# First loads of each stage split over two queues, more raw weight buffers, constants made in the first stage

## What was changed

- The two short stages are gone. GpSimd makes the constants at the beginning of `at0`, and SyncE loads the bias columns there.
- `at0` and `at1`: SyncE loads the context first, then two of the four pieces of Wk, then x; ScalarE's queue issues the other two pieces ahead of its other loads.
- `ff0` and `ff1`: the ring of raw weight buffers is 4 in `ff0` (in the memory of the layer norm's `z`) and 8 in `ff1`; ScalarE's queue issues the first four pieces; the pieces come in the order in which TensorE takes them; the first up tile waits for x one feature tile at a time.
- `qkv`: the last chunk of v is stored in four parts, each as soon as it is made.
- `sa`: the first q goes ahead of all else on ScalarE's queue beside the first k on SyncE's, and the rest is dealt out over both; the last chunk's reciprocal, scaling and store are done in two halves.

```diff
@@ stage_ff
-        w = Weights(st, [piece for j in range(FT) for piece in (w1[j], w2[j])])
         ln = LnTail(st, c, norm[0], norm[1], norm[2]) if norm else None
+        up_turn = [0, 1] + [2 * j - 2 for j in range(2, FT)]
+        down_turn = [2 * j + 3 for j in range(FT - 2)] + [2 * FT - 2, 2 * FT - 1]
+        pieces = [None] * (2 * FT)
+        for j in range(FT):
+            pieces[up_turn[j]] = w1[j]
+            pieces[down_turn[j]] = w2[j]
+        w = Weights(st, pieces, ring=8, raw=ln.z if ln else None)
...
                 x.sp_load(sp, 0)
-                w.sp_load(sp)
+                w.sp_load(sp, 4)
...
+                w.sp_load(act, 0, 4)
                 for k in range(4):
                     w.hi_piece(act, act.copy, k)
...
                 def up_tile(n, j):
-                    if j == 0:
+                    if j == 0 and not_first(n):
                         x.pe_ready(pe, n)
                     if isinstance(n, int) and n == 0:
-                        wait(pe, w.lo_made, 2 * j + 1)
+                        pe.wait_ge(w.lo_made, up_turn[j] + 1)
                     wait(pe, gelu_done, n * FT + j - 1)
                     for kt in range(KT):
+                        if j == 0 and not not_first(n):
+                            pe.wait_ge(x.lo_made, kt + 3)
...
                     if isinstance(n, int) and n == 0:
-                        wait(pe, w.lo_made, 2 * j + 2)
+                        pe.wait_ge(w.lo_made, down_turn[j] + 1)
@@ stage_qkv, last chunk
+                    for t in range(TT):
+                        sp.wait_ge(v_done, n * TT + t + 1)
+                        sp.dma_start(v_out[:, n * TT + t, :], v[:, t, :]).then_inc(v_stored, 16)
@@ stage_self, SyncE
                 for part, kind in K_PARTS:
                     load_first_k(sp, 0, part, kind)
-                load_q(sp, 0)
+                load_q(sp, 1)
                 put_row(0)
-                for q in range(2, NQ):
-                    for part, kind in K_PARTS:
-                        load_first_k(sp, q, part, kind)
-                    load_q(sp, q)
-                    load_v(sp, 0, slice(q * TT, q * TT + TT))
+                for part, kind in K_PARTS:
+                    load_first_k(sp, 3, part, kind)
+                load_q(sp, 3)
+                load_v(sp, 0, slice(2 * TT, 4 * TT))
@@ stage_self, ScalarE
-                load_v(act, 0, slice(0, TT))
+                load_q(act, 0)
                 for part, kind in K_PARTS:
                     load_first_k(act, 1, part, kind)
-                load_q(act, 1)
+                load_v(act, 0, slice(0, TT))
                 load_v(act, 0, slice(TT, 2 * TT))
+                for part, kind in K_PARTS:
+                    load_first_k(act, 2, part, kind)
+                load_q(act, 2)
@@ stage_self, VectorE, last chunk (GpSimd's scaling and the store likewise)
-                dve.reciprocal(total[:, n % 2, :], total[:, n % 2, :]).then_inc(inverse_done, 1)
+                for half in range(2):
+                    cols = slice(half * CH // 2, (half + 1) * CH // 2)
+                    dve.reciprocal(total[:, n % 2, cols], total[:, n % 2, cols]).then_inc(inverse_done, 1)
@@ stage_attend, SyncE
-                load_x(0)
                 sp.dma_start(ctx_sb[:, :, :], ctx_t).then_inc(ctx_loaded, 16)
-                for kt in range(KT):
+                for kt in range(2):
                     sp.dma_start(wk_sb[:, kt, :], wk[kt]).then_inc(ctx_loaded, 16)
-                for m in range(1, XR):
+                if first:
+                    sp.dma_start(c["cols"][:, :], first).then_inc(cols_loaded, 16)
+                for m in range(XR):
                     load_x(m)
@@ stage_attend, ScalarE
+                for kt in range(2, KT):
+                    act.dma_start(wk_sb[:, kt, :], wk[kt]).then_inc(ctx_loaded, 16)
@@ build
-        build_constants(nc, ctx, c)
-        load_columns(nc, ctx, d, c)
```

More of the change, by code:

```diff
@@ L101, in close @@
         self.nc.all_engine_barrier()
[L106 to L130, removed]
 class LnTail:
@@ L316, in halves @@
         return self.hi[:, k, cols], self.lo[:, k, cols]
[L319 to L331, removed]
 def stage_ff(nc, tag, c, x_t, residual, w1, w2, b1, b2_row, y_out, norm=None):
@@ L449, in body @@
                         x.make_both(dve, n + 1, 0)
+                    if not not_first(n):
+                        dve.wait_ge(w.lo_made, 2 * FT)
                     wait(dve, down_done, n * FT + FT)
@@ L462, in up_tile @@
                 def up_tile(n, j):
-                    if j == 0:
+                    if j == 0 and not_first(n):
                         x.pe_ready(pe, n)
                     if isinstance(n, int) and n == 0:
-                        wait(pe, w.lo_made, 2 * j + 1)
+                        pe.wait_ge(w.lo_made, up_turn[j] + 1)
                     wait(pe, gelu_done, n * FT + j - 1)
                     for kt in range(KT):
-                        last = mm3(pe, up[:, j % 2, :], *w.halves(2 * j, slice(kt * P, kt * P + P)),
+                        if j == 0 and not not_first(n):
+                            pe.wait_ge(x.lo_made, kt + 3)
+                        last = mm3(pe, up[:, j % 2, :], *w.halves(up_turn[j], slice(kt * P, kt * P + P)),
                                    *x.halves(0, kt, slice(0, CH)), start=(kt == 0), stop=(kt == KT - 1))
@@ L481, in down_tile @@
                         last = mm3(pe, acc[:, t, :], h_hi[:, j % 4, cols], h_lo[:, j % 4, cols],
-                                   *w.halves(2 * j + 1), start=(j == 0), stop=(j == FT - 1))
+                                   *w.halves(down_turn[j]), start=(j == 0), stop=(j == FT - 1))
                     last.then_inc(down_done, 1)
@@ L538, in body @@
                                      raw32(tile[:, u, kind // 2])).then_inc(qk_stored[u][kind], 16)
-                    wait(sp, v_done, n * TT + TT)
-                    sp.dma_start(v_out[:, bass.ds(n * TT, TT), :], v[:, :, :]).then_inc(v_stored, 16)
+                    if not_last(n):
+                        wait(sp, v_done, n * TT + TT)
+                        sp.dma_start(v_out[:, bass.ds(n * TT, TT), :], v[:, :, :]).then_inc(v_stored, 16)
+                        return
+                    for t in range(TT):
+                        sp.wait_ge(v_done, n * TT + t + 1)
+                        sp.dma_start(v_out[:, n * TT + t, :], v[:, t, :]).then_inc(v_stored, 16)
                 over_chunks(sp, body, last=3)
@@ L543, in _ @@
                     sp.wait_ge(s, NCH // 2 * 16)
-                sp.wait_ge(v_stored, NCH * 16)
+                sp.wait_ge(v_stored, (NCH - 1 + TT) * 16)
             @block.gpsimd
@@ L881, in _ @@
                         store(left_at[g - 6])
-                store(len(CHUNKS) - 1)
-                for s in att_stored:
-                    sp.wait_ge(s, len(CHUNKS) // 2 * 16)
+                n = len(CHUNKS) - 1
+                for half in range(2):
+                    first = (NW - 1) // G * S + (NQ - 1) * CH + half * CH // 2
+                    sp.wait_ge(att_done, n + half + 1)
+                    sp.dma_start(att_out[:, G - 1:G, first:first + CH // 2],
+                                 att[:, n % 2, half * CH // 2:(half + 1) * CH // 2].unsqueeze(1)
+                                 ).then_inc(att_stored[n % 2], 16)
+                sp.wait_ge(att_stored[0], len(CHUNKS) // 2 * 16)
+                sp.wait_ge(att_stored[1], (len(CHUNKS) // 2 + 1) * 16)
             @block.gpsimd
@@ L918, in leave, with leave_last @@
                 def leave(n):
[L919 to L922, removed]
+                    pool.wait_ge(inverse_spread[n % 2], (n // 2 + 1) * HG * 16)
                     pool.tensor_tensor(att[:, n % 2, :], att[:, n % 2, :], total[:, n % 2, :],
+                                       ALU.mult).then_inc(att_done, 1)
+                def leave_last(n, half):
+                    cols = slice(half * CH // 2, (half + 1) * CH // 2)
+                    pool.wait_ge(inverse_done, n + half + 1)
+                    pool.tensor_tensor(att[:, n % 2, cols], att[:, n % 2, cols], total[:, n % 2, cols],
                                        ALU.mult).then_inc(att_done, 1)
@@ L933, in _ @@
                         leave(left_at[g - 5])
-                leave(len(CHUNKS) - 1)
+                for half in range(2):
+                    leave_last(len(CHUNKS) - 1, half)
             @block.vector
@@ L1063, in weigh @@
                         if q == 0:
-                            pe.wait_ge(v_loaded[u], (w // 2 + 1) * NQ * 16)
+                            pe.wait_ge(v_loaded[u], ((w // 2 + 1) * NQ - (0 if u else 1)) * 16)
                     pe.wait_ge(exp_done, g * HG + HG)
@@ L1105, in stage_attend @@
 def stage_attend(nc, tag, c, x_t, residual, ctx_t, wq, q_bias, wk, k_bias, wv, v_row, norm, y_out, causal,
-                 norm_rows=None, enter=None, leave=None):
+                 norm_rows=None, enter=None, leave=None, first=None):
```

(28 more changed lines are left out.)

## The computation

```python
# block 0: causal cross-attention on the context, layer norm, feed-forward
Q = x @ Wq.T + bq;  K = ctx @ Wk.T + bk;  V = ctx @ Wv.T + bv
a = layer_norm(attend(Q, K, V, causal) + x, ln_g, ln_b)
x = gelu(a @ W1.T + b1) @ W2.T + b2 + a
# block 1: causal self-attention, cross-attention, feed-forward
q, k, v = split(layer_norm(x) @ Wqkv.T + bqkv)
x = x + attend(q, k, v, causal) @ Wproj.T + bproj
x = x + attend(layer_norm(x) @ Wq.T + bq, ctx @ Wk.T + bk, ctx @ Wv.T + bv) @ Wcaproj.T + bcaproj
x = x + gelu(layer_norm(x) @ W1.T + b1) @ W2.T + b2
```

## Where the time went without the edit

| | us |
| --- | --- |
| median of 3 runs | 3820.21 (3818.5 to 3820.89) |
| profiled execution, its time | 3821.99 |
| profiled execution, its span | 3820.3 |
| TensorE matmul busy | 3578.4 (94%) |
| VectorE busy | 1880.9 (49%) |
| ScalarE busy | 1452.3 (38%) |
| GpSimd busy | 1218.9 (32%) |

### Its profile

One profiled execution on the slowest core, in us unless ns is written; L12 is line 12 of the kernel. 1 busy time (PEld: TensorE's weight loads), 2 busy tenths in 40 slices (PEclk: granted clock), 3 DMA queues, 4 the chain that ended last, 5 costly groups with the idle time before them and its releaser, 6 DMA issues. The chain is left out here.

```text
span 3820.3 us, 56432 instructions
## 1 busy us (share of the span) xinstructions
PE 3578.4 (94%) x21224; PEld 2635.7 (69%) x21224; DVE 1880.9 (49%) x3918; ACT 1452.3 (38%) x2688; POOL 1218.9 (32%) x928
## 2 busy tenths in 40 slices
PE   7996999999979978999999999978999869999999
PEld 6885788888858864455445545537888758888887
DVE  5774333333322238666666666626777623333332
ACT  4775311111122213555555555553565431111111
POOL 3775500000001102455453454545555333000000
PEclk9998999999989987999999999989999989999999
DMA  3333311111125554133123213122222133000000
GB/s 97 117 109 100 115 54 45 44 45 44 45 77 201 193 165 100 39 85 90 48 69 95 68 48 88 29 83 62 67 78 78 42 92 101 33 33 33 33 33 22
DMA packets 227189, 286.68 MB, mean 75 GB/s; under 512 B 26342, under 2 KB 109798, under 8 KB 226944
## 3 DMA queue, kind: packets, MB, share of 16 engines
q1 hardware_dynamic: 223296, 278.14, 24.2%
q10 hardware_dynamic: 3648, 5.24, 0.5%
HBM read 173.49 MB, written 109.31 MB: 74 GB/s over the span
## 5 line engine op out<-in xcount | busy, mean ns | idle before, releaser
L991 ACT ACTIVATE sa_pt<-sa_sc 128x512 f32<-128x512 f32 (+3 forms) x1280 | 607.6, 536 | 500.1 <-PE sa_sc L1052 491.9
L440 DVE CAST ff_h_hi<-ff_act_out 128x512 fp32r<-128x512 f32 x256 | 147.5, 576 | 932.4 <-ACT ff_act_out L423 932.4
L423 ACT ACTIVATE ff_act_out<-ff_up,vector_columns 128x512 f32<-128x512 f32 x256 | 176.6, 690 | 1119.8 <-PE ff_up L79 1119.8
L953 DVE TENSOR_REDUCE sa_part_max<-sa_mp 128x1 f32<-128x512 f32 x768 | 482.4, 683 | 155.8 <-PE sa_mp L1040 155.2
L1040 PE MATMUL sa_mp<-sa_ks,sa_qs 96*128 96x512 f32 (+3 forms) x1280 | 476.4, 391 | 37.2 <-DMA sa_qs<-qk 21.4
L1052 PE MATMUL sa_sc<-sa_qs,sa_ks 97*128 97x512 f32 (+3 forms) x1280 | 490.8, 402 | 6.0 <-ACT sa_pt L991 5.7
L1052 PEld LDWEIGHTS sa_sc<-sa_qs,sa_ks 97*128 97x128 f32 x1280 | 238.8, 190 | 294.2 <-ACT sa_pt L991 151.8
L77 PE MATMUL ff_up<-ff_x_hi,ff_w_hi 128*128 128x512 f32 x1024 | 402.5, 393 | 38.4 <-POOL ff_w_lo L299 30.4
L77 PE MATMUL ff_acc<-ff_w_hi,ff_h_hi 128*128 128x512 f32 x1024 | 402.3, 393 | 0.0
L79 PE MATMUL ff_up<-ff_x_hi,ff_w_lo 128*128 128x512 f32 x1024 | 402.0, 393 | 0.0
L78 PE MATMUL ff_up<-ff_x_lo,ff_w_hi 128*128 128x512 f32 x1024 | 401.5, 392 | 0.0
(11 more groups left out here) (171 smaller groups left out, 6403.3 us busy)
## 6 DMA issues: line engine op xcount, KB each, us to landing
sa_ks<-qk SPq DMA_DIRECT2D x93, 256.0 KB, 4.3
sa_qs<-qk SPq DMA_DIRECT2D x93, 256.0 KB, 4.6
norm_t<-at_zt SPq DMA_DIRECT2D x64, 256.0 KB, 2.9
ff_x_raw<-norm_t SPq DMA_DIRECT2D x64, 256.0 KB, 6.0
ff_w_raw<-in_L_w SPq DMA_DIRECT2D x64, 256.0 KB, 2.7
ff_y<-y_a SPq DMA_DIRECT2D x16, 1024.0 KB, 6.0
qk<-qkv_hi SPq DMA_DIRECT2D x16, 1024.0 KB, 4.2
qk<-qkv_lo SPq DMA_DIRECT2D x16, 1024.0 KB, 6.5
```

Source lines behind the costliest of these rows:

```text
L423: act.activation(act_out[:, j % 2, :], up[:, j % 2, :], ACT.Gelu, bias=b1[:, j:j + 1]).then_inc(gelu_done, 1)
L440: dve.tensor_copy(h_hi[:, j % 4, :], act_out[:, j % 2, :]).then_inc(hi_done, 1)
L953: dve.tensor_reduce(found, mp[:, i % MP, 0:width], AX_X, ALU.max).then_inc(item_read, 1)
L991: act.activation(pt[:, g % PT, h, start:CH], sc[:, (g * HG + h) % SC, start:CH], ACT.Exp, scale=SCALE).then_inc(exp_done, 1)
```

## Timing with the edit

The kernel needs nearly the same time, 0.34% less.

The changed kernel takes 3806.22 us (median of 6 runs, 3802.39 to 3809.57), the kernel before 3819.52 us (median of 6, 3815.49 to 3820.89). The ratio is 0.9966 with a 95% interval of 0.9954 to 0.9977: faster by 0.34%, or 13.3 us, where 31.5 us were forecast.

What follows compares the result with a forecast made beforehand. The kernel was taken as bound by TensorE inside its stages, with TensorE waiting for first loads at stage starts. Gains of 5 + 15 + 6 + 1.5 + 2.5 + 1.5 = 31.5 us gave 3789 us, range 3776 to 3803 us.

Steps and rivals of the forecast that it cites:

- Its steady part is untouched: All stages: no gain is given back later, since each stage ends with a barrier and its steady part stays the same.
- 7.5 us for each feed-forward's start: Both feed-forwards: earlier first weights and a mostly removed wait for the first gelu save 7.5 us each, 15 us for both.
- 3.5 of it for earlier weights: Feed-forward starts: issuing weight piece 0 at once from ScalarE's queue cuts about 3.5 us of 9.2 us before the first matmul.
- the wait before the third up tile: Feed-forwards: the 3.99 us wait for the first gelu should mostly go, and some slow matmuls after it.
- 5 us for the whole start: Kernel start: first load at about 1 us instead of 5.63 us; 5 us gained, as late Wv then sets the pace.
- 6 us for the self-attention's start: Self-attention start: with k and q first on two queues, 6 us less of the 21.4 us of waits.
- 2.5 us for v's last store: Last v store, 4.6 us for 1024 KB: shrinks to a quarter behind the last tile, saving 2.5 us.
- 1.5 us for its end: Self-attention's end: handling its last chunk in halves saves 1.5 us.
- 1.5 us for the second attention: Second attention's start: 1.5 us saved, as its next waits soon take over.
- The way to the other side: Five starts: more transfers in flight delay those needed first by some 2 us each, giving 3830 us; chance of slower 0.01.

## Afterwards

### Why the prediction was wrong

The forecast was 3789 us (3776 to 3803); 3806.2 us were measured, 13.3 us gained of 31.5. The main cause: the waits for first loads did shrink, but the starts of the two feed-forwards gave 5.8 us instead of 15, and the first feed-forward then lost 4.3 us of that in a steady part that was to stay as it was. Two small edits to the changed kernel show both costs. With GpSimd held back while VectorE splits x it took 3794.1 us, 12.1 us less. With an unused tile of 32 bytes behind the layer norm's small tiles it took 3792.7 us, 13.6 us less; some 9 us of these the kernel before was losing too, so only 4.3 to 5.1 us of them are a cost of the change. Both edits together gave 3785.2 us.

Below, "lead" is how much earlier an event comes after the change, in the two profiled executions, which are 15.6 us apart.

- **"Its steady part is untouched", so that nothing is given back later.** This step failed. Using the layer norm's `z` as raw weight buffer moved the weight tiles of the first feed-forward in memory. Its up-tile matmuls went from 226.7 to 233.5 ns from start to start, its down tiles from 233.2 to 229.6, and the seven chunks after the first took 642.0 us instead of 637.7: 4.3 us lost. Moving that allocation alone in the kernel before made it 5.1 us slower (3823.96 us).
- **7.5 us for each feed-forward's start, 3.5 of it for earlier weights, the rest for the wait before the third up tile.** The first part nearly held: from the first load to the first matmul 6.6 and 6.1 us instead of 9.1 and 9.2. The second failed: the 4.0 us wait went, but from first matmul to first chunk's output both kernels need the same (97.3 and 97.2 us in the first, 95.9 and 95.9 in the second). The prediction had left out that work brought forward meets other work. Weights that land earlier, in more raw buffers, let GpSimd subtract without pause while VectorE splits x, and VectorE's 0.42 and 0.69 us became 1.50 and 1.64; what the earlier loads and what the deeper ring did to this was not tried apart. TensorE waited 3.3 and 3.2 us inside its first up tile and stayed at a granted clock of 0.50 (1.2 GHz) for 10 us. The two starts gave 2.6 and 3.2 us, 5.8 in all. With GpSimd held back they gave 6.7 and 9.6 us, about what was forecast. The Trainium skill, page "SBUF — State Buffer", section "SBUF: two separate sides", says that GpSimd and a VectorE operation in a two-port mode or with two SBUF inputs compete for one pair of ports, and that whichever starts first holds it for its whole instruction. The trace agrees: the cast's extra 1.1 us is nearly one GpSimd subtraction, 1.26 us alone and 1.50 beside VectorE's.
- **5 us for the whole start, since Wv sets the pace.** The reason was right and the size wrong. The first matmul came 7.4 us earlier, but Wv only 4.2; TensorE stood still for 5.7 us, its granted clock was 0.50 behind that, the value sums took 9.8 us instead of 7.1, and at 42 us the lead was 0.1 us. By the last softmax subtraction of the stage it was 1.6 us. That the lead was gone by 42 us is partly bad luck of this execution: in four others with the same start code the first softmax subtraction came at 38.2 to 41.6 us instead of 41.9. With Wv loaded early there was no wait for it, and that subtraction came at 35.2 us, though the kernel's time (3805.4 us) hardly moved.
- **6 us for the self-attention's start, 2.5 us for v's last store, 1.5 us for its end, 1.5 us for the second attention.** The lead grew by 4.3 us from the self-attention's first load to its first matmul, by 2.3 us between the last projection matmul and the self-attention's first load, by 0.9 us over the rest of the self-attention and by 2.4 us in the second attention. The first was 1.7 us too high, the next two held roughly. The last isn't shown: the second attention took from 536.0 to 542.4 us in six executions with the changed kernel's code, and 539.0 and 542.6 us in two with the code of the kernel before.
- **The way to the other side, transfers that delay each other,** cost little: the first x piece was cast 4.4 us behind its issue instead of 2.9 in the first feed-forward and 3.7 instead of 3.0 in the second, and both still started TensorE earlier. With these loads issued in the same way and GpSimd held back the time fell by 12.1 us.

One part of the lead wasn't earned: 3.6 us came between the first attention's last softmax subtraction and the first feed-forward's first load, a stretch that no edit touches. Stretches from 325 to 345 us, before and then after (us, busy time of TensorE, its weight loads, VectorE, ScalarE and GpSimd, granted clock, DMA share, GB/s):

```profile
325.00:345.00 20.00, 13.89 (x153) 11.53 (x151) 9.91 (x19) 12.43 (x23) 10.96 (x11) 0.76 0.39 119
```

```profile
325.00:345.00 20.00, 10.83 (x131) 9.16 (x132) 10.22 (x21) 12.62 (x20) 13.75 (x14) 1.00 0.33 99
```

The granted clock was 0.76 in one and 1.00 in the other. Over all profiled executions this drain, up to TensorE's last turn, took from 26.8 to 30.4 us with the same code. Such drifts may be why single runs of the changed kernel lie 7 us apart; that wasn't tried.

### What to carry to other kernels

A tile that is moved, added or shared can change the pace of every matmul that reads what lies behind it: compare start-to-start times and chunk times of untouched loops, for no wait shows it. Earlier loads and deeper buffers also let an engine run when it used to pause; ask whom it slows, and give way to the one on TensorE's path. Look at stops inside TensorE's first tiles of a stage: here they cost about twice their length. Before a gain of a few microseconds is put down to an edit, compare the same stage in other executions of the same code.

### What the hardware showed unexpectedly

- Matmuls of 128x512 whose operands lay at different remainders of 64 bytes (counted from the tile sizes) started every 233 ns instead of 226.7, with no wait in the trace, and one kind with equal remainders took 229.6; 32 unused bytes per partition were worth 13.6 us of 3806. The Trainium skill, page "SBUF — State Buffer", section "Operand start alignment", has an operand start at a multiple of its element size. All the tiles here do, as counted, and their speed still differs.
- VectorE's cast and subtraction of 128x512 took 1.50 and 1.64 us beside GpSimd's subtractions, 0.42 and 0.69 us without them.
- Waits of 3.2 us in all within the first up tile of the second feed-forward cost about twice their length, 6.4 us, with the granted clock at 0.50 meanwhile.
- The granted clock in drains with small matmuls differs between executions of the same instructions, 0.76 against 1.00, and such a drain took from 26.8 to 30.4 us.
